# Mamba stage: one VectorE product for two neighbouring states, and the group normalisation's small operations moved to ScalarE

### Which function is being tuned?

```python
def _gn(v, G=32, eps=1e-05):
    ...
    m = jnp.mean(g, axis=(2, 3, 4), keepdims=True)
    s = jnp.var(g, axis=(2, 3, 4), keepdims=True)
    return ((g - m) / jnp.sqrt(s + eps)).reshape(v.shape)

def _mamba_forward(x, ...):
    ...
    deltaA = jnp.exp(jnp.einsum('bld,dn->bldn', delta, A))
    deltaBu = jnp.einsum('bld,bln,bld->bldn', delta, Bm, u)
    def step(state, inp):
        dA, dBu, c_t = inp
        state = dA * state + dBu
        y = jnp.einsum('bdn,bn->bd', state, c_t)
        return (state, y)
    ...
x = x + _L1_conv_ref(_gn(x), ...)
```

### What was edited?

Products: at every even step VectorE now multiplies the banks of steps J and J+1 by delta\*u in one operation over 2x448 elements, where J+1 is not an own state; the four banks become one tensor for that. States 6 and 14, whose neighbours are own states, keep an operation for one bank. So a chunk has 6 double and 2 single operations in place of 14 single ones. Each double one waits until both banks are filled.

Group normalisation: the scaling of the moments, the copy of the group sums out of PSUM, the variance and the bias go from VectorE to ScalarE, as seven small activations there (two of them were there before); VectorE keeps one reduction. Some of them are issued a few steps earlier.

```diff
-    MOMENTS_AT, GROUP_AT, VAR_AT, RSTD_AT, BIAS_AT, NORM_AT, CLEAR_AT = 60, 66, 68, 70, 72, (80, 84), 86
+    MOMENTS_AT, GROUP_AT, VAR_AT, RSTD_AT, NORM_AT, CLEAR_AT = 60, 64, 66, 68, (80, 84), 86
...
-        pB = [ctx.enter_context(nc.psum_tensor(f"mb_pB{i}", [P, 512], F32)) for i in range(NDB)]
+        pB = ctx.enter_context(nc.psum_tensor("mb_pB", [P, NDB, 512], F32))
...
+            def take_moments(b):
+                after(a, norm_r, 2 * b)
+                a.wait_ge(g_ps, b + 1)
+                a.activation(gv[:, 0:2], pC[:, 0:2], ACT.Identity, scale=1.0 / HW).then_inc(var_s, 1)
+
             def rstd(b):
-                a.wait_ge(g_r, b + 1)
-                a.activation(rs[:, 0:1], gv[:, 2:3], ACT.Ln).then_inc(rs_l, 1)
+                if b == 0:
+                    a.wait_ge(pad_r, 3)
+                a.wait_ge(var_s, 4 * b + 1)
+                a.activation(gv[:, 3:4], gv[:, 0:1], ACT.Square).then_inc(var_s, 1)
+                a.activation(gv[:, 5:6], gv[:, 0:1], ACT.Identity, scale=-1.0).then_inc(var_s, 1)
+                a.wait_ge(var_s, 4 * b + 3)
+                a.activation(gv[:, 2:3], gv[:, 3:4], ACT.Relu, bias=gv[:, 1:2], scale=-1.0).then_inc(var_s, 1)
+                a.wait_ge(var_s, 4 * b + 4)
+                a.activation(rs[:, 0:1], gv[:, 2:3], ACT.Ln, bias=gv[:, 6:7]).then_inc(rs_l, 1)
                 a.wait_ge(rs_l, b + 1)
                 a.activation(rs[:, 1:2], rs[:, 0:1], ACT.Exp, scale=-0.5).then_inc(rs_r, 1)
+                a.wait_ge(rs_r, b + 1)
+                a.activation(gv[:, 4:5], rs[:, 1:2], ACT.Identity, scale=gv[:, 5:6]).then_inc(nb_r, 1)
...
-                v.tensor_reduce(mom[:, :], sums[0:C, :, :], AX, ALU.add).then_inc(mean_s, 1)
-                v.wait_ge(mean_s, b + 1)
-                v.tensor_scalar(mom[:, :], mom[:, :], 1.0 / HW, None, ALU.mult).then_inc(e_r, 1)
-
-            def variance(b):
-                v.wait_ge(g_ps, b + 1)
-                v.tensor_copy(gv[:, 0:2], pC[:, 0:2]).then_inc(var_s, 1)
-                v.wait_ge(var_s, 3 * b + 1)
-                v.tensor_tensor(gv[:, 3:4], gv[:, 0:1], gv[:, 0:1], ALU.mult).then_inc(var_s, 1)
-                v.wait_ge(var_s, 3 * b + 2)
-                v.tensor_tensor(gv[:, 2:3], gv[:, 1:2], gv[:, 3:4], ALU.subtract).then_inc(var_s, 1)
-                v.wait_ge(var_s, 3 * b + 3)
-                v.tensor_scalar(gv[:, 2:3], gv[:, 2:3], 0.0, 1e-5, ALU.max, ALU.add).then_inc(g_r, 1)
-
-            def norm_bias(b):
-                after(v, norm_r, 2 * b)
-                v.wait_ge(rs_r, b + 1)
-                v.scalar_tensor_tensor(gv[:, 4:5], gv[:, 0:1], -1.0, rs[:, 1:2], ALU.mult, ALU.mult).then_inc(nb_r, 1)
+                v.tensor_reduce(mom[:, :], sums[0:C, :, :], AX, ALU.add).then_inc(e_r, 1)
...
-                v.wait_ge(b_r, spread(J) + 1)
-                wide = pB[J % NDB][:, 0:CH]
-                v.tensor_tensor(wide, wide, du[:, g % 2, :], ALU.mult).then_inc(dbu_r, 1)
+                if is_own(J + 1):
+                    v.wait_ge(b_r, spread(J) + 1)
+                    wide = pB[:, J % NDB, 0:CH]
+                    v.tensor_tensor(wide, wide, du[:, g % 2, :], ALU.mult).then_inc(dbu_r, 1)
+                else:
+                    v.wait_ge(b_r, spread(J) + 2)
+                    wide = pB[:, J % NDB:J % NDB + 2, 0:CH]
+                    v.tensor_tensor(wide, wide, du[:, g % 2, :].unsqueeze(1).to_broadcast([P, 2, CH]), ALU.mult)\
+                        .then_inc(dbu_r, 2)
...
             for J in range(FIRST, TT + N_ST):
-                if 0 <= J < TT and not is_own(J):
+                if 0 <= J < TT and J % 2 == 0:
                     input_term(J)
                 if 0 < J <= TT:
                     scan(J - 1)
```

More of the change, by code:

```diff
@@ L945, in mamba @@
     gated, out_ps, added, nb_r, norm_r = sems("gated", "out_raw", "x1", "norm_bias", "normed")
-    raw_in, lev_r, x0_r, e_r, g_ps, var_s, g_r, rs_l, rs_r, x2_r, xres_in, stored, sq_r, pad_r = sems(
-        "raw_in", "levels", "x0", "moments", "group_raw", "var_step", "group_var", "group_log", "group_rstd", "xn",
+    raw_in, lev_r, x0_r, e_r, g_ps, var_s, rs_l, rs_r, x2_r, xres_in, stored, sq_r, pad_r = sems(
+        "raw_in", "levels", "x0", "moments", "group_raw", "var_step", "group_log", "group_rstd", "xn",
         "x0_kept", "x1_stored", "squares", "pads")
-    mean_s = S.sem("mb_mean_step")
     with ExitStack() as ctx:
@@ L966, in mamba @@
         sums, mom, junk = sb("sums", [P, 2, NCH]), sb("mom", [C, 2]), sb("junk", [C, CH])
-        gv, rs = sb("gv", [P, 5]), sb("rs", [P, 2])
+        gv, rs = sb("gv", [P, 7]), sb("rs", [P, 2])
         pJ = [ctx.enter_context(nc.psum_tensor(f"mb_pJ{i}", [P, 512], F32)) for i in range(3)]
@@ L1147, in decay @@
                     after(a, scan_r, J - NDB + 1)
-                    a.activation(pB[J % NDB][:, 0:CH], delta[:, g % 2, :], ACT.Exp, scale=S.Aneg[:, n:n + 1])\
+                    a.activation(pB[:, J % NDB, 0:CH], delta[:, g % 2, :], ACT.Exp, scale=S.Aneg[:, n:n + 1])\
                         .then_inc(own_exp, 1)
@@ L1194, in _ @@
                         square(b, c)
+                b = image_at(J, VAR_AT)
+                if b is not None:
+                    take_moments(b)
                 b = image_at(J, RSTD_AT)
@@ L1281, in _ @@
             v.memset(xn[:, 0:2], 0.0).then_inc(pad_r, 1)
+            v.memset(gv[:, 6:7], 1e-5).then_inc(pad_r, 1)
             for J in range(FIRST, TT + N_ST):
-                if 0 <= J < TT and not is_own(J):
+                if 0 <= J < TT and J % 2 == 0:
                     input_term(J)
@@ L1301, in _ @@
                     moments(b)
[L1302 to L1307, removed]
                 b = image_at(J, CLEAR_AT)
@@ L1336, in project_bc @@
                 if g < NCH or g % NCH == 5:
-                    pe.wait_ge(var_s, 3 * min(g // NCH + (g % NCH >= 5), S.B - 1) + 1)
+                    pe.wait_ge(var_s, 4 * min(g // NCH + (g % NCH >= 5), S.B - 1) + 1)
                 after(pe, part_r, 3 * g)
@@ L1368, in spread_b @@
                 after(pe, scan_r, J - NDB + 1)
-                pe.matmul(pB[J % NDB][:, 0:CH], S.sel_bc[:, n - sum(m < n for m in OWN), :], bc[:, g % 2, :], start=True,
+                pe.matmul(pB[:, J % NDB, 0:CH], S.sel_bc[:, n - sum(m < n for m in OWN), :], bc[:, g % 2, :], start=True,
                           stop=True).then_inc(b_r, 1)
```

### Where does the old version spend its time?

How to read it: one execution, slowest core, us unless ns; L and a number is a source line. 1 busy time by engine, 2 the same in 40 slices (tenths; PEclk the granted TensorE clock), 3 DMA queues, 4 the chain that set the end, 5 groups by cost and what they waited for, 6 DMA issues and landing times. The chain is left out here.

```text
span 11700.5 us, 149046 instructions
## 1 busy us (share of the span) xinstructions
PE 9832.0 (84%) x43519; PEld 4067.0 (35%) x43519; DVE 8689.6 (74%) x12058; ACT 7160.5 (61%) x12501; POOL 7371.8 (63%) x6572
## 2 busy tenths in 40 slices
PE   2647888888888888888888889959988869889989
PEld 1313333333333333333333345533344432222222
DVE  7878999999999999999999965562244434444444
ACT  0276776767677676767767657734555545555555
POOL 2407888888888888888888865522222225455545
PEclk9868999999999999999999999979988879999999
DMA  4444545555454555555455432216411115555555
GB/s 147 194 191 160 177 172 176 173 177 176 175 176 172 176 174 177 176 174 175 172 176 178 167 106 95 93 56 211 154 50 51 45 55 134 140 133 143 137 136 128
DMA packets 305354, 1719.62 MB, mean 147 GB/s; under 512 B 44753, under 2 KB 109854, under 8 KB 253214
## 3 DMA queue, kind: packets, MB, share of 16 engines
q1 hardware_dynamic: 300180, 1709.17, 45.5%
q10 hardware_dynamic: 4394, 1.13, 0.0%
HBM read 1467.29 MB, written 217.16 MB: 144 GB/s over the span
## 5 line engine op out<-in xcount | busy, mean ns | idle before, releaser
L1450 POOL TENSOR_TENSOR mb_hC<-mb_state,mb_C 128x448 f32<-128x448 f32 x3584 | 4020.3, 1134 | 731.3 <-DVE mb_state L1271 710.1
L1378 PE MATMUL mb_pY<-mb_hC,ident 128*128 128x448 f32 x7168 | 3245.9, 539 | 0.5 <-POOL mb_hC L1450 0.4
L1271 DVE TENSOR_TENSOR_SCAN mb_state<-mb_dA,mb_state,mb_pB 128x448 f32<-128x448 f32 x2688 | 3028.5, 1131 | 1.0
L1154 ACT ACTIVATE mb_dA<-mb_delta,Aneg 128x448 f32<-128x448 f32 x3136 | 1971.0, 657 | 489.2 <-DVE mb_delta L1246 434.7
L1255 DVE TENSOR_TENSOR mb_pB<-mb_pB,mb_du 128x448 f32<-128x448 f32 x3136 | 1900.2, 606 | 0.6 <-PE mb_pB L1369 0.4
L2702 POOL TENSOR_TENSOR me_t<-me_t,me_y 128x448 f32<-128x448 f32 x896 | 1050.9, 1173 | 1113.0 <-DVE me_y L2691 1113.0
L1369 PE MATMUL mb_pB<-mb_bc,sel_bc 96*128 96x448 bf16 x3136 | 1108.7, 354 | 666.6 <-DVE mb_state L1271 662.7
L2594 ACT ACTIVATE me_hid<-me_pH,moe_b 128x448 f32<-128x448 f32 x1792 | 1032.7, 630 | 902.4 <-PE me_pH L2539 902.0
L1378 PEld LDWEIGHTS mb_pY<-mb_hC,ident 128*128 128x128 f32 x7168 | 1365.4, 191 | 342.2 <-issue 243.4
L2691 DVE SCALAR_TENSOR_TENSOR me_y<-me_pY,moe_b,me_cwide 128x448 f32<-128x448 f32 x896 | 611.2, 682 | 1118.9 <-PE me_pY L2548 1079.2
L1369 PEld LDWEIGHTS mb_pB<-mb_bc,sel_bc 96*128 96x128 bf16 x3136 | 300.5, 96 | 2362.5 <-issue 2221.8
(11 more groups left out here) (503 smaller groups left out, 15577.5 us busy)
## 6 DMA issues: line engine op xcount, KB each, us to landing
mb_C<-mamba_c SPq DMA_DIRECT2D x896, 896.0 KB, 4.4
me_cwide<-expert_weights SPq DMA_DIRECT2D x224, 896.0 KB, 10.3
mb_B<-mamba_c SPq DMA_DIRECT2D x224, 448.0 KB, 4.3
xe_x<-in_x_dram SPq DMA_DIRECT2D x16, 1568.0 KB, 6.5
dw_x<-in_x_dram SPq DMA_DIRECT2D x16, 1568.0 KB, 9.1
h_conv<-dw_h SPq DMA_DIRECT2D x16, 1568.0 KB, 6.1
hs_h<-h_conv SPq DMA_DIRECT2D x16, 1568.0 KB, 8.3
h_pointwise<-pw_h SPq DMA_DIRECT2D x16, 1568.0 KB, 5.1
```

The costliest lines, as they stand in the source:

```text
L1154: a.activation(dA[:, k % NDA, :], delta[:, g % 2, :], ACT.Exp, scale=S.Aneg[:, n:n + 1]).then_inc(exp_r, 1)
L1271: v.tensor_tensor_scan(h[:, n, :], *terms, h[:, n, CH - 1:CH] if g % NCH > 0 else 0.0, ALU.mult, ALU.add)\
L1378: pe.matmul(pY[:, 0:CH], S.ident[:, :], prod[:, J % NPR, :], start=False, stop=(n == N_ST - 1)).then_inc(y_r, 1)
L1450: g_eng.tensor_tensor(prod[:, J % NPR, :], h[:, n, :], cs[:, n, :], ALU.mult).then_inc(prod_r, 1)
```

### How long did it take before?

| | |
|---|---|
| time before, median of 3 runs | 11703.47 us (11700.35 to 11703.53) |
| profiled execution, its own time | 11702.27 us |
| its span | 11700.5 us |
| busy over the span | TensorE 9832.0, VectorE 8689.6, GpSimd 7371.8, ScalarE 7160.5 us |
| busy in 3000 to 5000 us, inside the Mamba stage | VectorE 1997.50, TensorE 1773.34, GpSimd 1751.72, ScalarE 1405.61 us of 2000 |
| granted TensorE clock in 3000 to 5000 us | 1.00 |
| VectorE scans (line 1271), all forms | 3584, of 1070 to 1136 ns |
| VectorE products with delta\*u (line 1255) | 3136, 606 ns each; 0.6 us idle ahead of all of them together |

### Faster or slower?

The kernel needs nearly the same time, 0.21% less.

The changed kernel takes 11673.47 us (median of 15 runs) against 11699.05 us of the kernel before in the same comparison: ratio 0.9979, 95% interval 0.9972 to 0.9987. That is 25.6 us, where 55 us were forecast; the time lies inside the forecast range.

The account below looks back on a forecast made before the run. The prediction took VectorE to bound the Mamba stage: 75 us from the normalisation plus 60 us from paired products, less 80 us of new waits, made 55 us saved. Predicted 11,645 us, range 11,575 to 11,715.

Parts of the forecast that it names:

- VectorE bounds the stage: Mamba stage: VectorE is busy 1997.50 of 2000 us, so what leaves its queue leaves the time unless a wait replaces it.
- The normalisation's 75 us: Group normalisation: small operations holding VectorE about 2.4 us an image go to ScalarE, saving 75 us over 31 images.
- The 0.045 us a pair, 60 us in all: Products with delta*u: each doubled one saves an operation's fixed part, 0.045 us; 6 a chunk over 224 chunks save 60 us.
- The wait: Double product of states 10 and 11: TensorE fills the second bank late, about 0.35 us once a chunk, 80 us in all.
- The strongest way to the other side: TensorE stays behind for a second pair of each chunk: 0.9 us of waits a chunk, 200 us, giving 11,770 us.

### Why 25.6 us came out where 55 us were forecast

**The main cause.** The change made the kernel 25.6 us faster, since moving the small normalisation operations off VectorE gains about 80 us, and pairing the products loses about 50 us: it saves 59 us of VectorE's queue, and the scans with the waits for TensorE behind them hold that queue 110 us longer. With the moved normalisation alone the kernel took 11616.51 us against 11704.15 us (ratio 0.9925), with the pairing alone 11753.32 us (ratio 1.0045). Nearly all of the waits stand at one place of a chunk, ahead of the double product of states 10 and 11, whose second bank TensorE fills only after the output projection of the chunk before. With that projection issued one step later, the same kernel took 11549.51 us (ratio 0.9868), and the waits, as the profile's table counts them, went from 96.5 to 6.9 us.

**VectorE bounds the stage: right.** What left its queue left the time wherever no wait took its place. With the moved normalisation alone, 78 us less in the queue became 88 us less in the time, within the interval of the ratio.

**The normalisation's 75 us: right.** Start to next start on VectorE, the moved operations, with the reduction that stayed, held 80.2 us before and 1.8 us after. About two fifths of it was a single operation of the variance, on one element a partition, which held the queue for 1.09 us an image. ScalarE took the operations over without VectorE waiting for it. But the two halves of the change don't quite add up. With the pairing alone, in the chunk of an image in which VectorE still does the variance, the wait at states 10 and 11 is 0.16 us; with both halves it is 0.48 us, which is 10 us over the images. Probably TensorE catches up while VectorE does the variance; no run shows that by itself.

**The 0.045 us a pair, 60 us in all: right.** A single product held the queue for 0.52 us, a double one for 0.99 us; over the stage the products' part fell by 58.8 us, 44 ns for each of the 1344 operations saved. The durations alone mislead: 606 ns for one bank and 1085 ns for two would make it 127 ns a pair, but neighbours overlap in the queue. The Trainium skill ("Vector Engine (DVE) Microarchitecture Reference", section "Measured stream behaviour on trn2") puts the fixed cost of an instruction after this overlap at about 75 ns, for streams of 32-bit integers; here, in float32 with PSUM as one source and the target, the trace shows 44 ns, and that decides.

**The wait: right in mechanism and place, wrong in size.** The forecast had one wait a chunk of 0.35 us, at the pair of states 10 and 11, 80 us in all. Measured were 0.465 us there, 104 us in all, and 19 us more at two other pairs, less the 12 us that scans behind scans gave back: 110 us. This step failed, and it is the whole of the miss; the two savings came out within 4 us.

Three things were missing from that term. First, the 0.35 us was not the sum of the forecast's own terms. The second bank 0.04 us late by the rows, and TensorE's run of projections beginning 0.4 us later, since its first fill waits for a scan behind a double product, make 0.44 us, 99 us in all. In the traces, counted from that first fill, VectorE asks for the bank 0.65 us sooner than before (10.11 us for 10.77, medians) and TensorE begins to fill it 0.33 us sooner (10.11 for 10.44), so that the fill is shown to end 0.36 us late. That 0.35 us lies so near is luck.

Second, the forecast took the bank as ready where its fill is shown to end. In the changed kernel the product starts 0.11 us behind that end, in 221 of the 223 waits at this place, and that is about what lies between 80 and 104 us. Third, the 14 us at states 8 and 9 and the 5 us at 4 and 5 weren't in the sum at all; all of the 5 us and half of the 14 us lie in chunks in which TensorE's granted clock fell (last section). The 55 us were the difference of savings of 135 us and a wait of 80 us, so a wait 30 us longer took more than half of them.

**The strongest way to the other side**, a second late pair in every chunk with 200 us of waits, did not come: the pairs other than 10 and 11 had 19 us. With states 10 and 11 as two single products and the other pairs double, the waits fell from 96.5 to 8.8 us by the table of waits, and the kernel took 11569.46 us (ratio 0.9884).

### What carries over to other kernels?

An operation made wider saves the fixed part of an instruction but asks for its last input earlier; before it is widened, follow back each input's producer, in its own order of issue, and see what stands ahead of it. Here six pairs a chunk saved 0.26 us and one late bank cost 0.47 us; moving one unrelated instruction on the producer turned the loss into a gain. And short chains of dependent small operations are worth moving off a full engine: what they cost there can't be told from their size, and is to be read from start to next start.

### What was not expected of the hardware?

TensorE's granted clock, which before did not fall inside the stage, now falls at times. Windows of the changed kernel (from:to, length, busy us of each engine, then the granted clock), and the timeline of TensorE in them:

```profile
3679.00:3683.00 4.00, 2.77 (x8) 0.89 (x7) 4.00 (x6) 3.34 (x7) 3.07 (x3) 1.00 0.65 229
3683.00:3687.00 4.00, 3.35 (x6) 1.59 (x7) 4.00 (x5) 2.42 (x4) 2.52 (x3) 0.57 0.32 129
```

```profile
3679.76 0.92 PE L1378 MATMUL mb_pY<-mb_hC,ident 128*128 128x448 f32 x2
...
3683.65 0.53 PE L1369 MATMUL mb_pB<-mb_bc,sel_bc 96*128 96x448 bf16 x1 [1.47 <-DVE mb_state L1276]
3683.97 1.70 PE L1378 MATMUL mb_pY<-mb_hC,ident 128*128 128x448 f32 x2
```

With products paired, scans come in twos, and TensorE, caught up at the start of a chunk, waits 1.47 us at a stretch for the one that frees a bank. Behind this wait the clock is at 1.2 GHz for a moment, in place of 2.4 GHz (0.57 is the mean of the window), and a sum of states takes 1.70 us in place of 0.92. The Trainium skill ("TensorE: Matmul & The Clock Gate", section "The HAM clock gate") says that the clock follows how busy the array has been of late and knows only these two levels; the trace agrees, with records at 1.0 and 0.5 alone.

In the stage there were 38 such falls, with the moved normalisation alone 3, all at its end. Of the 38, 29 stand beside a wait of about 1.47 us and nine beside one of 1.16 us; but the stage has 159 waits of about 1.47 us, so most of them bring no fall. A fall has a price. In the changed kernel, 3 images without a fall took 184.18 us on average, 17 with one 184.57 us, and 10 with two 185.04 us. That is about 0.44 us a fall, some 16 us in all by this estimate; the added time lies ahead of the double products of states 4, 8 and 10 of these chunks, where VectorE waits longer. The estimate rests on a comparison of images within one run, and no run changed the clock alone.
